# Score product of a recommendation kernel: six shares in half row tiles instead of four in whole ones

**Profiler page.** One profiled execution on the slowest core, in us unless ns is written; L12 is line 12 of the kernel. 1 busy time (PEld: TensorE's weight loads), 2 busy tenths in 40 slices (PEclk: granted clock), 3 DMA queues, 4 the chain that ended last, 5 costly groups with the idle time before them and its releaser, 6 DMA issues.

```text
span 2674.2 us, 47078 instructions
## 1 busy us (share of the span) xinstructions
PE 2317.7 (87%) x18176; PEld 1333.7 (50%) x18176; DVE 841.5 (31%) x3239; ACT 1293.8 (48%) x2625; POOL 1513.7 (57%) x1607
## 2 busy tenths in 40 slices
PE   1556578998876899999999999999999999999999
PEld 1344445555554555555555555555555444444443
DVE  1244433333454344434444344434433100000000
ACT  1122134555422455555555555555554566666666
POOL 7777777777777777777777777777770000000000
PEclk9877779999977999999999999999999999999999
DMA  3111149999811788888888888888886899999999
GB/s 106 54 53 54 53 162 344 348 356 340 306 54 54 261 283 277 287 287 280 295 282 286 285 291 275 289 283 292 285 285 237 313 402 405 402 396 398 401 396 379
DMA packets 224941, 724.32 MB, mean 271 GB/s; under 512 B 44880, under 2 KB 45008, under 8 KB 224720
## 3 DMA queue, kind: packets, MB, share of 16 engines
q1 hardware_dynamic: 173520, 616.36, 62.3%
q0 software_dynamic: 51200, 104.96, 12.9%
HBM read 311.54 MB, written 409.60 MB: 270 GB/s over the span
## 4 chain that ended last, share of the span: by engine, by line
PE 55%; POOL 25%; issue 9%; DVE 5%; ACT 4%; DMA 3%; SPq 0%; ACTq 0%
PE sc L299 41%; POOL x L279 25%; PE c L351 4%; PE c L394 4%; DMA scores<-score 2%; PE ft L321 2%; ACT score L488 2%; PE c L380 2%; DVE inv L739 1%; PE c L366 1%; DVE c_b L751 1%; DVE logit L633 0%; PE c L407 0%; DVE total L738 0%; ACT s_tr L529 0%
## 5 line engine op out<-in xcount | busy, mean ns | idle before, releaser
L279 POOL DMA_INDIRECT x<-table,idx x1600 | 1513.1, 946 | 491.8 <-issue 487.5
L299 PE MATMUL sc<-tab,final_t 128*128 128x500 f32 x3200 | 1458.1, 609 | 15.9 <-DMA tab<-table_t 11.5
L488 ACT ACTIVATE score<-sc 128x500 f32<-128x500 f32 x1600 | 916.4, 587 | 542.8 <-PE sc L299 447.3
L299 PEld LDWEIGHTS sc<-tab,final_t 128*128 128x128 f32 x3200 | 605.4, 197 | 736.5 <-issue 571.9
L321 PE MATMUL ft<-fixed,x 128*128 128x128 f32 x1600 | 275.8, 300 | 174.6 <-DMA x<-table,idx 174.6
L321 PEld LDWEIGHTS ft<-fixed,x 128*128 128x128 f32 x1600 | 201.3, 160 | 204.2 <-DMA x<-table,idx 172.9
L646 DVE TENSOR_REDUCE sum_ab<-xt 128x8 f32<-128x1536 f32 x128 | 220.8, 1745 | 55.2 <-ACT xt L520 55.1
L516 ACT ACTIVATE xt<-ft 128x512 f32<-128x512 f32 x256 | 152.9, 597 | 144.6 <-PE ft L321 140.4
L394 PE MATMUL c<-xt,q_pad 128*32 128x192 f32 x4096 | 207.1, 361 | 4.0 <-ACT q_all L540 1.1
L394 PEld LDWEIGHTS c<-xt,q_pad 128*32 128x32 f32 x4096 | 137.8, 122 | 65.5 <-ACT q_all L540 16.1
L351 PE MATMUL c<-x,c_a 128*32 128x129 f32 x4096 | 147.8, 304 | 22.8 <-DVE c_c L633 21.1
(11 more groups left out here) (88 smaller groups left out, 1304.1 us busy)
## 6 DMA issues: line engine op xcount, KB each, us to landing
scores<-score SPq DMA_DIRECT2D x800, 500.0 KB
tab<-table_t SPq DMA_DIRECT2D x400, 500.0 KB
x<-table,idx POOLq DMA_INDIRECT x1600
idx<-index SPq DMA_DIRECT2D x1, 800.0 KB, 4.4
fixed<-consts SPq DMA_DIRECT2D x1, 458.0 KB, 5.2
w_sb<-w SPq DMA_DIRECT2D x1, 256.0 KB, 5.2
wt_sb<-w_t SPq DMA_DIRECT2D x1, 256.0 KB, 5.1
b_rows<-bias_rows SPq DMA_DIRECT2D x1, 64.0 KB, 5.2
```

Source lines behind the costliest of these rows:

```text
L279: pool.indirect_dma_start(x[g % X_BUFS][:, t, 0:HID], None, table, bass.IndirectOffsetOnAxis(ap=idx[:, g * NT + t:g * NT + t + 1], axis=0) ...
L299: nc.tensor.matmul(sc[n % SCORE_BANKS][:, 0:COLS], final_t[:, row:row + P], tab[r][:, c * COLS:(c + 1) * COLS], start=True, stop=True).the ...
L488: nc.scalar.activation(score[st % SLOTS][:, c * COLS:(c + 1) * COLS], sc[n % SCORE_BANKS][:, 0:COLS], ACT.Copy)\
```

**Old kernel.**

| | before |
|---|---|
| time, median of 3 | 2670.74 us (2667.87 to 2673.26) |
| profiled execution: time, span | 2676.06 us, 2674.2 us |
| TensorE matmul busy | 2317.7 us (87%) |
| GpSimd (gathers) busy | 1513.7 us (57%) |
| ScalarE busy | 1293.8 us (48%) |
| read from HBM, written | 311.54 MB, 409.60 MB |
| mean rate over the span | 270 GB/s |

**Task.**

```python
item_emb = lut[seq]                                   # 1024 x 200 x 128
u = item_emb @ s_w + s_b                              # four capsules
for _ in range(3):
    capsule_b = jnp.where(m == 0, -10000.0, capsule_b)
    c = jax.nn.softmax(capsule_b, axis=1)
    v = squash(jnp.einsum('bks,bksd->bkd', c, u))
    capsule_b = capsule_b + jnp.einsum('bksd,bkd->bks', u, v)
w = jax.nn.softmax(jnp.einsum('bd,bkd->bk', lut[seq[:, -1]], v), axis=-1)
final = jnp.einsum('bk,bkd->bd', w, v)                # 1024 x 128
score = final @ emb_table.T                           # 1024 x 100000, float32
```

**Modification.** The unit of a share becomes the half row tile of 64 sequences: six shares of 1, 2, 2, 3, 3 and 5 halves. Two halves form a whole tile, computed and stored as before; an odd half is one product made of two matmuls with 64 columns of weights each, for the two 500-item parts of a piece, which write partitions 0 to 63 and 64 to 127 of one bank. ScalarE copies that bank in one instruction, and two transfers of 64 rows x 500 items store it. The number of products stays 1600; the table is read six times instead of four. The most that stand in a gap now depend on the share.

```diff
-SHARES = ((0, 1), (1, 2), (3, 2), (5, 3))
+HALF = P // 2
+SHARES = (1, 2, 2, 3, 3, 5)
...
-FILL = (4, 6, 3, 4, 6, 5, 6, 4)
+FILL = {1: (2, 4, 2, 2, 4, 3, 4, 3), 2: (4, 6, 3, 4, 6, 5, 6, 4), 3: (5, 6, 3, 4, 7, 6, 6, 5), 5: (5, 6, 3, 4, 7, 6, 6, 5)}
...
-OF_SHARE = [n * NPIECE * SPLITS for _, n in SHARES]
+OF_SHARE = [n * NPIECE for n in SHARES]
...
+def blocks(s):
+
+    row = HALF * sum(SHARES[:s])
+    whole, half = divmod(SHARES[s], 2)
+    return [(row + m * P, SPLITS) for m in range(whole)] + [(row + whole * P, 1)] * half
...
 def groups_needed(s):
-    return (SHARES[s][0] + SHARES[s][1]) * PER_TILE
+    return sum(SHARES[:s + 1]) * HALF // G
...
 def planned():
...
-        for gap, most in enumerate(FILL):
+        for gap in range(GAPS):
             first = n
-            while n < TOTAL and n - first < most:
-                done = i - 2 + (gap >= 6)
-                if groups_needed(locate(n)[0]) > done:
+            while n < TOTAL:
+                s = locate(n)[0]
+                if n - first >= FILL[SHARES[s]][gap] or groups_needed(s) > i - 2 + (gap >= 6):
                     break
                 n += 1
...
+                        sp.wait_ge(copied, done)
+                        if products == SPLITS:
+                            sp.dma_start(out[row:row + P, q * PIECE:(q + 1) * PIECE], from_slot[:, :]).then_inc(landed, 16)
+                        else:
+                            for c in range(SPLITS):
+                                at = q * PIECE + c * COLS
+                                sp.dma_start(out[row:row + HALF, at:at + COLS], from_slot[c * HALF:(c + 1) * HALF, 0:COLS])\
+                                    .then_inc(landed, 16)
                         store += 1
...
+                row, products = blocks(s)[m]
+                bank = sc[n % SCORE_BANKS]
+                if products == SPLITS:
+                    nc.tensor.matmul(bank[:, 0:COLS], final_t[:, row:row + P], tab[r][:, c * COLS:(c + 1) * COLS],
+                                     start=True, stop=True).then_inc(scored, 1)
+                    return
+                for c in range(SPLITS):
+                    last = nc.tensor.matmul(bank[c * HALF:(c + 1) * HALF, 0:COLS], final_t[:, row:row + HALF],
+                                            tab[r][:, c * COLS:(c + 1) * COLS], start=True, stop=True)
+                last.then_inc(scored, 1)
```

More of the change, by code:

```diff
@@ L52 @@
 SCORE_BANKS = 3
-FILL = (4, 6, 3, 4, 6, 5, 6, 4)
+FILL = {1: (2, 4, 2, 2, 4, 3, 4, 3), 2: (4, 6, 3, 4, 6, 5, 6, 4), 3: (5, 6, 3, 4, 7, 6, 6, 5), 5: (5, 6, 3, 4, 7, 6, 6, 5)}
+GAPS = 8
 BEFORE_EXP = 2
 LAST_BODY = NG + 1
-PER_TILE = P // G
-OF_SHARE = [n * NPIECE * SPLITS for _, n in SHARES]
+OF_SHARE = [n * NPIECE for n in SHARES]
 TOTAL = sum(OF_SHARE)
-assert TOTAL == BATCH // P * NPIECE * SPLITS
+assert TOTAL == BATCH // HALF * NPIECE
+def blocks(s):
+    row = HALF * sum(SHARES[:s])
+    whole, half = divmod(SHARES[s], 2)
+    return [(row + m * P, SPLITS) for m in range(whole)] + [(row + whole * P, 1)] * half
+STORES = [len(blocks(s)) * NPIECE for s in range(len(SHARES))]
 def locate(n):
@@ L67, in locate @@
         s += 1
-    q, left = divmod(n, SHARES[s][1] * SPLITS)
-    return s, q, *divmod(left, SPLITS)
+    q, left = divmod(n, SHARES[s])
+    m, c = divmod(left, SPLITS)
+    return s, q, m, c, sum(STORES[:s]) + q * len(blocks(s)) + m
 def groups_needed(s):
-    return (SHARES[s][0] + SHARES[s][1]) * PER_TILE
+    return sum(SHARES[:s + 1]) * HALF // G
 def planned():
@@ L88, in planned, with landings @@
     return plan, n
+def landings():
+    at, of = [0] * SLOTS, []
+    for s in range(len(SHARES)):
+        for _ in range(NPIECE):
+            for _, products in blocks(s):
+                slot = len(of) % SLOTS
+                at[slot] += 16 if products == SPLITS else 32
+                of.append(at[slot])
+    return of
 def chunk_tiles(c):
@@ L223, in build @@
         plan, in_bodies = planned()
+        landing = landings()
         block = ctx.enter_context(nc.Block())
@@ L249, in _ @@
                 load(number)
-            store = 0
-            for s, (first, tiles) in enumerate(SHARES):
+            store = done = 0
+            for s in range(len(SHARES)):
                 for q in range(NPIECE):
[L253 to L258, removed]
+                    for row, products in blocks(s):
+                        done += products
+                        from_slot, landed = score[store % SLOTS], stored[store % SLOTS]
+                        sp.wait_ge(copied, done)
[6 more added lines that the diff above has]
+                                    .then_inc(landed, 16)
                         store += 1
@@ L264, in _ @@
             for m in range(SLOTS):
-                sp.wait_ge(stored[m], 16 * ((store - 1 - m) // SLOTS + 1))
+                sp.wait_ge(stored[m], landing[(store - 1 - m) // SLOTS * SLOTS + m])
         @block.gpsimd
@@ L286, in product @@
             def product(n):
-                s, q, m, c = locate(n)
+                s, q, m, c, _ = locate(n)
                 number = s * NPIECE + q
@@ L297, in product @@
                     pe.wait_ge(copied, n - SCORE_BANKS + 1)
-                row = (SHARES[s][0] + m) * P
-                nc.tensor.matmul(sc[n % SCORE_BANKS][:, 0:COLS], final_t[:, row:row + P],
-                                 tab[r][:, c * COLS:(c + 1) * COLS], start=True, stop=True).then_inc(scored, 1)
+                row, products = blocks(s)[m]
[8 more added lines that the diff above has]
+                last.then_inc(scored, 1)
             def fill(i, gap):
@@ L481, in copy_score @@
             def copy_score(n):
[L482 to L486, removed]
+                _, _, _, c, store = locate(n)
+                slot = store % SLOTS
+                if c == 0 and store >= SLOTS:
+                    act.wait_ge(stored[slot], landing[store - SLOTS])
                 act.wait_ge(scored, n + 1)
-                nc.scalar.activation(score[st % SLOTS][:, c * COLS:(c + 1) * COLS], sc[n % SCORE_BANKS][:, 0:COLS], ACT.Copy)\
+                nc.scalar.activation(score[slot][:, c * COLS:(c + 1) * COLS], sc[n % SCORE_BANKS][:, 0:COLS], ACT.Copy)\
                     .then_inc(copied, 1)
```

**Forecast.** TensorE was taken to set the pace from body 14 on, with transfers a close second limit. A gain of 106 us less 22 and 19 left 65 us, giving 2608 us, range 2545 to 2685 us.

**After the run.** The kernel now needs 4.3% more time.

The changed kernel takes 2792.15 us in the median (2767.35 to 2799.54), the kernel before 2672.0 us: a ratio of 1.0431, with a 95% interval of 1.0396 to 1.0466. It is 4.3% slower, and it lies outside the forecast range.

A forecast was written before the change was run, and what follows sets the result against it.

The forecast's parts named there:

- gain of 106 us: From body 14 on, where TensorE sets the pace: 124 products leave this stretch at 0.856 us each, saving 106 us.
- losses of 22 us: Bodies of shares 1 and 2: table reread for every two products, about 2 us more over eleven bodies, 22 us.
- 19 us (more bytes a product at the end): At the end: 0.358 instead of 0.341 MB a product, 0.04 us more for 489 products, 19 us.
- products would move out of the last stretch: Fill plan: 334 instead of 210 products stand in bodies 0 to 13, so 124 leave the TensorE-bound stretch.
- Side-by-side halves should cost what a whole product does: Odd halves' matmuls on TensorE: two abreast cost no more than one whole product, judged from 351 against 428 ns.
- the routing's four-abreast matmuls: Price source for halves: 64 passes of 192 columns, four abreast, took 2.81 us, 351 ns for eight.
- such a move gains nothing: From body 14 on: moving products within the stretch that TensorE bounds gains nothing.
- priced at 400 GB/s, 0.895 us a product: At the end: 0.358 MB a product moves at 400 GB/s, taking 0.895 us, 0.04 us more each.
- a few microseconds: Bodies 32 and 33 run partly empty while the last share waits for all groups: estimated at a few microseconds.

**Why the prediction was wrong.**

The main cause of the slowdown: the six shares add more work than the earlier start saves. The largest parts are the two more readings of the table (413.94 instead of 311.54 MB read from HBM) and the half products that stand between whole ones. Cutting each table load to 80 of its 128 rows, which brings the bytes back to about those of before, alone gives 66 us; one whole-width matmul in place of each pair of half-width ones alone gives 47 us. Storing a half in rows of 4000 instead of 2000 bytes gives nothing alone, and 28 us once the pairs are gone. With all three out the kernel takes 2627.5 us: 165 us less than the changed kernel's 2792.2, but only 44 us less than the kernel before. So costs of 165 us stand against a gain of 44; the three alone add up to 113 us, and the rest shows only when they go together.

The forecast was 2608 us, made of a gain of 106 us (124 products moved out of the stretch that TensorE bounds) and losses of 22 us (rereading the table in the bodies) and 19 us (more bytes a product at the end). In what follows a stage is counted from the matmul that closes a group in one body to that in another, and the last stretch from the last closing to the end. Point by point:

- **That products would move out of the last stretch held; that this would cost little did not.** The last stretch shrank from 559.6 to 501.8 us. But the forecast let the products move into the earlier bodies at no cost except the 22 us for rereading the table, and from body 3 to 18 these became 91 us longer (34.6 and 56.5). Fewer table bytes alone give 45 of the 91 back. Even with all three costs out, 34.6 us remain (337.8 + 647.9 against 332.8 + 618.3): the ten bodies from 8 to 18 then take 64.8 us each with 381 products, where they took 61.8 with 276, so the idle time there did not hold all that was added. Nor had the gathers room: in the kernel before GpSimd issued one after the other, 62.4 us for the 50 of a body, and in the changed kernel it waits 149.2 us for TensorE to read the tiles that they fill. This step missed by 69 us.
- **"Side-by-side halves should cost what a whole product does" failed where halves and whole products alternate.** The two halves do run side by side, and in the first share, where halves follow one another, four of them take 3.55 us, as four whole ones do. But a half product with two whole ones takes 2.86 us where whole ones would take 2.57. The forecast had read its price from the routing's four-abreast matmuls, which follow each other 64 passes long, and then used it for single halves between whole products. A whole-width matmul in the half's place shortens the thirteen bodies from 18 to 31 by 45.8 us (919.0 to 873.2), 3.5 us for 14 half products each. (The other 53 us by which these bodies grew are 52 more products, about one us each; that such a move gains nothing had been said.)
- **The last stretch was priced at 400 GB/s, 0.895 us a product; it took 1.003** (501.8 us for 500 products). This term missed by 54 us. The transfers there moved 353 GB/s where they moved 397 before, at nearly the same busy share. With fewer table bytes the stretch took 461.1 us, with TensorE busy for 456.7 of them; with whole matmuls alone it stayed at 501.0, so the pairs did not set it.
- **The partly empty bodies cost more than "a few microseconds".** From body 31 to 33 there are 32 products fewer, 27 us at 0.856 each, and only 8.3 us were saved: TensorE is busy for 86 of 109 us there, where it had been for 106 of 117. That is 19 us.

The four, 69 + 46 + 54 + 19 = 188 us, are nearly the distance from 2608 us to the profiled span of 2797.8 us. The range failed with the sum: each rate and price had been taken at the best that a row of the kernel before showed.

What the changeover looks like, in the timeline of the changed kernel (start us, us, engine and line; L339 is the pair of half-width matmuls, four passes a product, L335 a whole product, two passes; PEld is the weight load, in brackets its engine's idle time before). First four halves in a run, in the first share:

```profile
486.26 3.62 PE L339 MATMUL sc<-tab,final_t 128*64 128x500 f32 x16
489.81 0.33 PE L399 MATMUL c<-fixed,s_nat 128*128 128x128 f32 x1
```

Then four whole products before the next half, in the last stretch:

```profile
2604.23 3.62 PE L335 MATMUL sc<-tab,final_t 128*128 128x500 f32 x8
2607.78 1.06 PE L339 MATMUL sc<-tab,final_t 128*64 128x500 f32 x4
```

Both take 3.55 us from start to start. The place where the width changes, with the weight loads:

```profile
2603.24 0.20 PEld L339 LDWEIGHTS sc<-tab,final_t 128*64 128x64 f32 x4 [0.74 <-ACT score L529]
2603.24 1.06 PE L339 MATMUL sc<-tab,final_t 128*64 128x500 f32 x4
...
2604.23 0.30 PEld L335 LDWEIGHTS sc<-tab,final_t 128*128 128x128 f32 x2 [0.79 <-issue]
2604.23 1.10 PE L335 MATMUL sc<-tab,final_t 128*128 128x500 f32 x2
...
2604.76 0.19 PEld L335 LDWEIGHTS sc<-tab,final_t 128*128 128x128 f32 x1 [0.23 <-issue]
```

The weight load of the whole product comes after 0.79 us of idle time, when the pair's stretch of 0.99 us (2604.23 - 2603.24) is over, and stands at the same start as its matmul; the load for its second pass follows within 0.30 us, inside the pass that runs. The loads of the pair, too, start with its matmul. So the overlap of weight loads with matmuls breaks off at these changes of width. The Trainium skill, "TensorEngine Tiling (Array Packing)", Key Properties, says that "Changing tiling mode (not just tile) drains the TensorE"; the trace agrees with it, at 0.24 to 0.29 us for a half product between whole ones. That the drain is the mechanism was not tried by itself.

What stays open is why the transfers at the end fall from 397 to about 353 GB/s at a busy share near 1. Neither long store rows alone (354) nor a sixth score tile (362) brought the old rate back, and it stayed at 358 with all three costs out.

**What to carry to other kernels.**

Splitting work finer to start it earlier pays only if the idle time that it fills is idle on every resource that the finer split loads more: here TensorE had idle time in the bodies without products, but the gathers ran without a pause and the table reads used up the transfers' room. The price of a narrow matmul is to be read from the order in which it will stand: alternating widths was dearer here than a run of one width (2.86 us for a half product and two whole ones, 3.55 us for four of either kind in a row). When transfers and TensorE both stand at full share, price the stretch by bytes as well as by products, and keep a margin on the rate.

**What the runs showed of the hardware.**

Store rows of 2000 bytes instead of 4000 made no difference that the time shows in the changed kernel (2792.2 and 2805.5 us). A busy share near 1 of the transfer engines went with 397 GB/s in one mix of transfers and 353 in another, so the share doesn't tell the rate. GpSimd's gathers, where they had nothing to wait for, took 62.4 us for 50, beside 276 score products in ten bodies as beside 494 in thirteen. One table tile fewer lengthened the stage from body 3 to 8 from 367.4 to 426.0 us and the next from 674.8 to 757.5 us, though a sixth score tile came with it.
